# Fetching three of 416 table gathers row by row on SyncE's queue in a product-network kernel

## What was changed

In tiles 4, 8 and 12 GpSimd leaves out one of its 26 gathers, that of the last column of the second half of the features. SyncE fetches those 128 rows instead: it loads eight row numbers from SBUF into eight registers, issues eight DMAs of one row (256 bytes) whose source address comes from the register, and goes on to the next eight. It does so from the time when all row numbers are there, for the three tiles in order, 384 rows in all, without a bounds check. The last column of these tiles goes to a buffer of its own for each tile (`lent`), so SyncE waits for no buffer. TensorE waits for the 128 row DMAs beside the block's remaining gather.

```diff
+    LENT = (4, 8, 12)
+    AHEAD = 8
+    LENT_C, LENT_H = FH - 1, 1
+
+    def landed(t, k):
+
+        return sum(16 * (2 * len(BLOCKS[k]) - (k == len(BLOCKS) - 1 and v in LENT)) for v in range(t % BUF, t + 1, BUF))
...
+        lent = [sb(f"lent{i}", [P, 2, E]) for i in range(len(LENT))]
...
+        lent_loaded = [sem(f"lent_loaded{i}") for i in range(len(LENT))]
...
+            sp.wait_ge(rows_ready, 2)
+            for i, t in enumerate(LENT):
+                for p0 in range(0, P, AHEAD):
+                    rows = [sp.value_load(idx_row[p:p + 1, t, LENT_H, LENT_C:LENT_C + 1])
+                            for p in range(p0, p0 + AHEAD)]
+                    for p, row in enumerate(rows, p0):
+                        sp.dma_start(lent[i][p:p + 1, LENT_H, :],
+                                     table_rows[bass.ds(row, 1), :]).then_inc(lent_loaded[i], 16)
             sp.wait_ge(sig_ready, 1)
...
+                            if t in LENT and (c, h) == (LENT_C, LENT_H):
+                                continue
+                            dst = lent[LENT.index(t)][:, h, :] if t in LENT and c == LENT_C else emb[s][:, c, h, :]
                             nc.gpsimd.indirect_dma_start(
-                                emb[s][:, c, h, :], None, table_rows,
+                                dst, None, table_rows,
                                 bass.IndirectOffsetOnAxis(ap=idx_row[:, t, h, c:c + 1], axis=0)
                             ).then_inc(gathered[s][k], 16)
...
-                pe.wait_ge(gathered[s][k], (t // BUF + 1) * len(BLOCKS[k]) * 2 * 16)
+                pe.wait_ge(gathered[s][k], landed(t, k))
+                if t in LENT and LENT_C in BLOCKS[k]:
+                    pe.wait_ge(lent_loaded[LENT.index(t)], P * 16)
...
                 for i, c in enumerate(BLOCKS[k]):
+                    src = lent[LENT.index(t)] if t in LENT and c == LENT_C else emb[s][:, c, :, :]
                     last = nc.tensor.transpose(turned[:, i * P:(i + 1) * P],
-                                               emb[s][:, c, :, :].rearrange("p h e -> p (h e)"), ident[:, :])
+                                               src[:, :, :].rearrange("p h e -> p (h e)"), ident[:, :])
```

## The program it belongs to

```python
emb = tables[jnp.arange(N_FEAT)[None, :], inputs]        # [2048, 26, 64]
flat = emb.reshape(B, N_FEAT * EMBED)
lz = flat @ lin_w + lin_b                                # [2048, 256]
delta = jnp.einsum('bfe,of->boe', emb, inner_w)
lp = jnp.sqrt(jnp.sum(delta * delta, axis=-1))           # [2048, 256]
h = jax.nn.relu(jnp.concatenate([lz, lp], axis=1) @ w1 + b1)
return jax.nn.sigmoid(h @ w2 + b2)                       # [2048, 1]
```

## Baseline

| | |
|---|---|
| time, median of 3 runs | 547.72 us (547.6 to 548.42) |
| the profiled execution | 547.41 us, span 545.6 us |
| TensorE matmul busy | 354.0 us (65%) |
| GpSimd busy | 393.7 us (72%) |
| VectorE, ScalarE busy | 178.6 us (33%), 171.3 us (31%) |
| mean granted TensorE clock | 0.74 |
| 16 DMA engines: the gathers' queue, SyncE's and ScalarE's queues | 19.5%, 1.6% and 0.1% of their time |

### Its profile

One profiled execution on the slowest core, in us unless ns is written; L12 is line 12 of the kernel. 1 busy time (PEld: TensorE's weight loads), 2 busy tenths in 40 slices (PEclk: granted clock), 3 DMA queues, 4 the chain that ended last, 5 costly groups with the idle time before them and its releaser, 6 DMA issues.

```text
span 545.6 us, 9205 instructions
## 1 busy us (share of the span) xinstructions
PE 354.0 (65%) x3654; PEld 308.2 (56%) x3654; DVE 178.6 (33%) x630; ACT 171.3 (31%) x580; POOL 393.7 (72%) x424
## 2 busy tenths in 40 slices
PE   1898787764946748375674738746494664837567
PEld 0597666653835637365573727636384563826456
DVE  4601616250614205161231515224061430616124
ACT  1301625251515215061340515224051420506134
POOL 6777777777777777777777777777777777777720
PEclk9999889895587856787576775778557775657757
DMA  7221222122122222222222221212212122122200
GB/s 163 26 28 26 29 28 28 28 28 28 28 26 28 28 28 26 27 28 28 26 28 28 28 26 27 28 27 28 27 28 26 28 28 26 28 28 28 28 12 2
DMA packets 20156, 16.26 MB, mean 30 GB/s; under 512 B 11794, under 2 KB 13458, under 8 KB 20114
## 3 DMA queue, kind: packets, MB, share of 16 engines
q0 software_dynamic: 13312, 13.66, 19.5%
q1 hardware_dynamic: 6144, 1.95, 1.6%
q10 hardware_dynamic: 658, 0.07, 0.1%
HBM read 15.64 MB, written 0.01 MB: 29 GB/s over the span
## 4 chain that ended last, share of the span: by engine, by line
POOL 58%; issue 19%; PE 14%; DVE 4%; SPq 2%; ACT 1%; DMA 1%; POOLq 0%; DVEq 0%
POOL emb L183 58%; PE head L225 4%; PE head L245 3%; DVE pairs L310 3%; PE sums L283 2%; PE gram L271 2%; PE turned L236 2%; SPq L157 1%; PE gram L218 1%; DMA idx_raw<-in_r_inputs_dram 1%; ACT xt L300 1%; DMA emb<-in_L_rec_tables_dram,idx_row 0%; PE gram L201 0%; PE head L289 0%; DVE linT L319 0%
## 5 line engine op out<-in xcount | busy, mean ns | idle before, releaser
L183 POOL DMA_INDIRECT emb<-in_L_rec_tables_dram,idx_row x416 | 392.7, 944 | 128.7 <-issue 126.2
L310 ACT COPY pairs<-gram 26x56 f32<-26x56 f32 (+1 forms) x512 | 122.7, 240 | 62.1 <-PE gram L271 55.3
L310 DVE COPY pairs<-gram 26x56 f32<-26x56 f32 (+1 forms) x512 | 127.8, 250 | 35.4 <-PE gram L271 27.2
L236 PE MATMUL turned<-ident,emb 128*128 128x128 f32 x208 | 51.4, 378 | 110.9 <-DMA emb<-in_L_rec_tables_dram,idx_row 94.6
L271 PE MATMUL gram<-xt 64*128 64x104 f32 x1024 | 95.8, 349 | 34.3 <-DVE pairs L310 26.4
L271 PEld LDWEIGHTS gram<-xt 64*128 64x128 f32 x1024 | 86.3, 252 | 44.3 <-ACT pairs L310 32.6
L245 PE MATMUL head<-xt,fold 64*32 64x64 f32 x1664 | 100.9, 286 | 0.0
L236 PEld LDWEIGHTS turned<-ident,emb 128*128 128x128 f32 x208 | 31.3, 184 | 121.4 <-DMA emb<-in_L_rec_tables_dram,idx_row 111.1
L245 PEld LDWEIGHTS head<-xt,fold 64*32 64x32 f32 x1664 | 89.0, 142 | 12.7 <-issue 12.3
L300 ACT COPY xt<-turned 128x512 f32<-128x512 f32 x32 | 32.6, 1020 | 192.3 <-PE turned L236 192.3
L300 DVE COPY xt<-turned 128x512 f32<-128x512 f32 (+1 forms) x32 | 22.2, 694 | 210.6 <-PE turned L236 210.6
(11 more groups left out here) (36 smaller groups left out, 45.4 us busy)
## 6 DMA issues: line engine op xcount, KB each, us to landing
emb<-in_L_rec_tables_dram,idx_row POOLq DMA_INDIRECT x416, 2.7
lin_sb<-in_L_rec_lin_w_dram SPq DMA_DIRECT2D x1, 1664.0 KB, 8.6
idx_raw<-in_r_inputs_dram SPq DMA_DIRECT2D x4, 48.8 KB, 7.1
w_sb<-in_L_rec_w_dram ACTq DMA_DIRECT2D x1, 64.0 KB
inner_sb<-in_L_rec_inner_w_dram SPq DMA_DIRECT2D x1, 26.0 KB, 2.5
idx_raw<-in_r_inputs_dram SPq DMA_DIRECT2D x1, 6.5 KB, 2.2
idx_raw<-in_r_inputs_dram ACTq DMA_DIRECT2D x1, 6.5 KB, 2.5
lin_b_sb<-in_L_rec_lin_b_dram ACTq DMA_DIRECT2D x1, 1.0 KB
```

What stands on the lines that cost most here:

```text
L183: nc.gpsimd.indirect_dma_start(emb[s][:, c, h, :], None, table_rows, bass.IndirectOffsetOnAxis(ap=idx_row[:, t, h, c:c + 1], axis=0)).then ...
L236: last = nc.tensor.transpose(turned[:, i * P:(i + 1) * P], emb[s][:, c, :, :].rearrange("p h e -> p (h e)"), ident[:, :])
L310: last = copy(dst[:, :, first:first + STEP_B - j:QUAD, :], src[j * SLOTS:j * SLOTS + F, :, :, j, l * Q:l * Q + nf])
```

## Measured

Run time went down by 0.79%.

The changed kernel takes 543.48 us (median of 6, 542.46 to 545.45) beside 547.84 us for the kernel before (median of 6): a ratio of 0.9921, 95% interval 0.9901 to 0.9941. That is 4.4 us less, between 3.2 and 5.4 us by the interval. The forecast was 544.0 us. The profiled execution took 542.46 us, with a span of 540.7 us instead of 545.6 us.

A forecast was written before the change was run, and what follows sets the result against it. GpSimd's 416 gathers, one every 1.249 us, were taken to bound the kernel; three fewer save 3.75 us: 547.72 - 3.75 = 543.97, likeliest 544.0 us. The range's upper bound reaches into the late case; its figures are not given.

The forecast's parts named there:

- Each gather taken out ahead of tile 15 brings the end forward by one slot.: GpSimd's queue: each gather leaving before tile 15 saves 1.249 us if nothing else becomes late; three make 3.75 us.
- SyncE is in time if a row takes less than about 1.06 us, and still so up to about 1.15 us because some lateness is hidden.: SyncE's 384 rows, wanted at tile 12 near 425 us from a 14.9 us start; about 0.8 us a row expected.
- about 32 us nearly hidden at tile 12: Lateness of tile 12's rows that stays nearly hidden, since GpSimd fills tile 13 meanwhile and waits only before tile 14.
- If the loads do not overlap, a row costs 1.25 us and the end comes near 582 us.: Strongest opposing case, SyncE: loads cost as much as an issue; tile 12's column lands near 497 us, some 38 us late.
- The end follows the last gather by a fixed tail.: Stretch after GpSimd's last gather: its length stays fixed, so an earlier last gather brings the end forward equally.
- the case of a late SyncE: SyncE's row fetches exceed the limit of about 1.15 us a row; each 0.1 us a row beyond costs 38 us.

## Review

### Why the prediction was right

The main cause: GpSimd's queue of gathers sets the time of this kernel, and three of its 416 slots, 1.249 us each, were taken out of it. Three slots are 3.75 us; the end of TensorE's last wait for a gather moved by 3.70 us (522.62 to 518.92 us), and the measured change was 547.84 to 543.48 us, ratio 0.9921 (0.9901 to 0.9941), which holds 3.75 us.

- **"Each gather taken out ahead of tile 15 brings the end forward by one slot."** Shown. With the three gathers left out and nothing fetched in their place the kernel took 543.91 us beside 547.27 (0.9938, 0.9924 to 0.9952); with the rows fetched and all gathers kept it took 547.59 us (1.0003, 0.9991 to 1.0014). The gain goes with the slots, and the fetches cost at most 0.8 us by that interval. With five gathers taken out, the last in tile 15, the time fell by 4.1 to 5.7 us (0.9910, 0.9895 to 0.9925) and the end of that wait moved by 4.94 us, which is four slots and not five. The limit to gathers ahead of tile 15 is real: tile 15's last two gathers land while TensorE is busy with the block before.
- **"SyncE is in time if a row takes less than about 1.06 us, and still so up to about 1.15 us because some lateness is hidden."** A row took 0.75 us where 0.8 was expected, and the last of 384 rows was issued at 306 us, 120 us before tile 12's column was transposed (425.8 us). That a row came so near 0.8 us was partly luck: the 0.8 us had the loads overlap and an issue at the 0.58 us of the weight loads, but the loads ran one after another, and an issue took 0.225 us. With SyncE's work doubled, to about 1.5 us a row, the kernel took 692.0 us: GpSimd stood still for what went beyond 28 us of lateness at each of the three tiles, 143.9 us in all, and the span grew by 149.5 us. The prediction had about 32 us nearly hidden at tile 12. The traces make it about 22 us, because TensorE's own work from that column on takes 92.6 of the 114.9 us that the changed kernel has left. With 22 the limit is an estimated (425.8 + 22 - 14.9) / 384 = 1.13 us a row.
- **"If the loads do not overlap, a row costs 1.25 us and the end comes near 582 us."** The loads indeed did not overlap in any trace, but the price was wrong. With one load at a time a row took 0.97 us and the kernel 544.2 us. The prediction took the issue of a DMA at about the 0.58 us of the weight loads and as much again for the load. With one load at a time a one-row issue took 0.264 us and a load 0.492 us; with eight, an issue took 0.225 us, the first load 0.527 us and each of the others 0.27 us. The Trainium skill, DMA: Bandwidth & Descriptors, section "Latency and other measured facts", gives a floor of about 600 ns for a tensor load and says that the compiler unrolls four times to amortize it. The traces agree that loads in a row are cheaper each, but all three of these medians lie below that floor. By the page's 0.6 us in place of 0.492, a row with single loads would be an estimated 1.08 us.
- **"The end follows the last gather by a fixed tail."** Not quite, and this may be the last 0.6 us: the median fell by 4.4 us and the sum was 3.75. In the profiled pair the tail behind the last gather was 1.20 us shorter at a mean granted clock of 0.81 instead of 0.65. The clock's levels are 1.2 and 2.4 GHz, so both tails are mixtures. With the gathers left out and nothing fetched the tail was 23.50 us at 0.65, with one load at a time 22.85 us at 0.65, with five gathers taken out 21.72 us at 0.81. So the tail varies by more than the surplus, in kernels with and without SyncE's fetches, one trace of each. The kernel before, too, ranged from 546.05 to 548.35 us over 17 executions. That the tail is the whole of the surplus was not shown, and the interval of the ratio does not need it.

The prediction's doubt, an upper bound that reached into the case of a late SyncE, came from the unmeasured price of a register load. The rows of the kernel before had no load in them, and the 0.58 us of a weight load was the wrong stand-in for the issue of a one-row DMA.

### What to carry to other kernels

When one queue paces the whole kernel (equal starts, nothing but its own issue gap before each), expect a piece moved to an idle queue to be worth one slot of it (here 3.70 us for three and 4.94 us for four), as long as the helper finishes before the piece is wanted. Work out the helper's limit per piece first, since lateness beyond what is hidden went to the end at full price. Take for what is hidden the smaller of two figures: how long the pacing queue can go on without the piece (28 us here), and how much the consumer can still catch up before the end (22 us). Look for pieces behind the last wait of the consumer (here the last two gathers of the last tile): leaving one of them out gained nothing. To know what a per-row DMA costs, look for an issue of the same small size, not for any issue on that queue.

### What was not expected of the hardware

- On SyncE's queue the issue of a DMA of one 256-byte row from a register's address took 0.225 us, against 0.58 and 0.59 us for the weight loads in the trace before.
- A register load from SBUF that stood behind a DMA issue took 0.492 us (one load at a time) or 0.527 us (first of eight), one that stood behind another load 0.27 us. The loads did not overlap; a row went from 0.97 to 0.75 us because seven of eight loads were the short kind. Why a load behind a DMA issue is longer was not shown.
- With eight loads at a time, 384 loads and 384 row DMAs beside the gathers left the gathers' median at 944 ns, and so did 768 of each: no contention between the two queues could be seen.
